# An expert layer: the queue's place for the next up weights, and who splits the second expert's weights first

**Profiler page.** One profiled execution on the slowest core, in us unless ns is written; L12 is line 12 of the kernel. 1 busy time (PEld: TensorE's weight loads), 2 busy tenths in 40 slices (PEclk: granted clock), 3 DMA queues, 4 the chain that ended last, 5 costly groups with the idle time before them and its releaser, 6 DMA issues. The chain is left out here.

```text
span 1048.5 us, 14826 instructions
## 1 busy us (share of the span) xinstructions
PE 799.5 (76%) x3807; PEld 565.2 (54%) x3808; DVE 850.7 (81%) x932; ACT 502.3 (48%) x810; POOL 388.5 (37%) x304
## 2 busy tenths in 40 slices
PE   1127859888999759999999989999515777877774
PEld 1016647666776457866867767777313333433332
DVE  7998979999852038979899897999556999999885
ACT  3333642332202143445463544533126888988884
POOL 3862422443327460225080532410263445432211
PEclk9999879899899868999999999999857889888998
DMA  3327833330023584456675757552284344331111
GB/s 127 97 74 248 276 128 126 126 130 30 1 91 141 212 270 128 169 183 217 203 239 167 244 194 236 175 166 82 102 260 100 91 101 111 90 82 31 41 41 40
DMA packets 66241, 146.00 MB, mean 139 GB/s; under 512 B 7731, under 2 KB 7731, under 8 KB 65907
## 3 DMA queue, kind: packets, MB, share of 16 engines
q1 hardware_dynamic: 54422, 112.68, 32.5%
q0 software_dynamic: 9728, 25.17, 9.5%
q10 hardware_dynamic: 2016, 7.34, 2.3%
HBM read 103.75 MB, written 41.42 MB: 138 GB/s over the span
## 5 line engine op out<-in xcount | busy, mean ns | idle before, releaser
L1004 POOL TENSOR_TENSOR wul<-rawu,wuh 128x704 f32 (+1 forms) x64 | 112.7, 1791 | 215.2 <-ACT wuh L1042 215.0
L1229 PE MATMUL ps_o<-wd,bh 128*128 (+1 forms) x282 | 131.9, 603 | 12.5 <-ACT y_sb L1037 10.3
L1218 PE MATMUL ps<-wuh,ah 128*128 x376 | 129.1, 343 | 6.6 <-POOL wul L1004 4.6
L1218 PE MATMUL ps<-wul,ah 128*128 x376 | 123.6, 329 | 0.0
L1218 PE MATMUL ps<-wuh,al 128*128 x376 | 123.5, 328 | 0.0
L777 PE MATMUL ps_u<-xh,s13h 128*128 128x512 f32 (+1 forms) x192 | 83.7, 436 | 37.0 <-DVE hf L613 19.5
L1545 PE MATMUL ps_i<-wq,xqT 128*128 128x512 bf16 x256 | 76.8, 467 | 34.8 <-DVE pre L1492 33.7
L1229 PEld LDWEIGHTS ps_o<-wd,bh 128*128 128x128 f32 (+1 forms) x282 | 50.5, 193 | 62.1 <-issue 61.8
L777 PE MATMUL ps_u<-xl,s13h 128*128 128x512 f32 (+1 forms) x192 | 81.0, 422 | 0.0
L777 PE MATMUL ps_u<-xh,s13l 128*128 128x512 f32 (+1 forms) x192 | 80.3, 418 | 0.0
L1218 PEld LDWEIGHTS ps<-wuh,ah 128*128 128x128 f32 x376 | 73.2, 195 | 10.0 <-issue 9.7
(11 more groups left out here) (222 smaller groups left out, 2084.9 us busy)
## 6 DMA issues: line engine op xcount, KB each, us to landing
rawu<-w SPq DMA_DIRECT2D x64, 352.0 KB, 3.7
rows_in<-xslots SPq DMA_DIRECT2D x47, 256.0 KB, 3.4
yslots<-y_sb SPq DMA_DIRECT2D x47, 256.0 KB, 3.2
xslots<-zero SPq DMA_DIRECT2D x9, 1280.0 KB, 6.4
k_in<-kT SPq DMA_DIRECT2D x32, 256.0 KB, 3.5
wd<-w SPq DMA_DIRECT2D x32, 256.0 KB, 2.8
piece<-wp SPq DMA_DIRECT2D x16, 512.0 KB, 5.2
raw<-wp ACTq DMA_DIRECT2D x14, 512.0 KB, 4.0
```

The lines of the kernel that those rows point to most:

```text
L1004: pool.tensor_tensor(buffer(wul, n, j), rawu[:, j], f32(buffer(wuh, n, j)), ALU.subtract).then_inc(s["pool_lo"], 1)
L1218: last = pe.matmul(ps[:, p, 0:F], l_[:, p, c], r_, start=(c == 0 and k == 0), stop=(c == CK - 1 and k == 2))
L1229: last = pe.matmul(ps_o[:], bh[0:r, p, f], buffer(wd, n, f)[0:r], start=f == 0, stop=f == FT - 1)
```

**Starting point.**

| what | value |
|---|---|
| median of 3 runs | 1053.3 us (1051.82 to 1054.85) |
| profiled execution | 1050.33 us, span 1048.5 us |
| PE busy | 799.5 us (76%) |
| DVE busy | 850.7 us (81%) |
| ACT busy | 502.3 us (48%) |
| POOL busy | 388.5 us (37%) |
| expert matmuls up (L1218), three groups | 129.1 + 123.6 + 123.5 us |
| expert matmuls down (L1229) | 131.9 us, 12.5 us idle before them |
| 375 to 400 us: PE busy, granted clock | 15.41 us, 0.70 |
| 400 to 450 us: PE busy, granted clock | 50.00 us, 0.98 and 1.00 |
| 450 to 700 us: PE busy | 236.69 of 250 us |

**Task.**

```python
t = x.reshape(-1, 512)                       # 2048 tokens
scores = softmax(t @ gate_w.T)               # 16 experts
weights, indices = top_k(scores, 2)
for e in range(16):                          # w1, w3: 352 x 512, w2: 512 x 352
    w_e = sum(where(indices == e, weights, 0.0), axis=-1)
    y = y + (silu(t @ w1[e].T) * (t @ w3[e].T)) @ w2[e].T * w_e[:, None]
```

**Modification.** In the queue's program for a block, the request for the up weights after block i+2 (with its waits for POOL) moves from the last place to the first, ahead of the rows of block i+3, the store of block i-3, the loads for the second layer and the down weights after block i-2. In ACT's program, the split of the second expert's weights moves from block 0's program, behind `gatev` of block 0, to the prologue, ahead of the rounding `ah` of block 1.

```diff
@@ sync @@
                 def body(i, p, u, part, held, at):
-                    ahead = not (type(i) is int and i >= NBLK - 3)
+                    if not (type(i) is int and i >= NBLK - 3):
+                        when_more(sp, i + 2, turn, up_weights)
                     if not (type(i) is int and i >= NBLK - NROWS):
                         rows_load(i + NROWS, part, False)
                     if not (type(i) is int and i < 3):
...
                     if type(i) is not int or i >= 2:
                         when_more(sp, i - 2, turn_after, down_weights)
-                    if ahead:
-                        when_more(sp, i + 2, turn, up_weights)
@@ scalar @@
                 def body(i, p, u, part, held, at):
                     ahead = not (type(i) is int and i >= NBLK - 2)
-                    if is_first(i):
-                        held[at] = looked_up(i)
                     if ahead:
                         held[at + 1] = looked_up(i + 1)
...
-                    for k in ((at, at + 1) if is_first(i) else (at + 1,)) if ahead else ():
-                        follows, n = held[k]
+                    if ahead:
+                        follows, n = held[at + 1]
                         with act.If(follows > 0):
                             split_up(n)
...
                 a_hi(0, 0, False)
                 split_up(0)
                 exps(0)
+                follows, n = looked_up(0)
+                with act.If(follows > 0):
+                    split_up(n)
                 every_block(act, body)
```

**Outcome.** Slower: a run takes 0.66% more time than it did.

| | before | after |
|---|---|---|
| median | 1053.3 us (12 runs, 1048.99 to 1056.18) | 1060.46 us (12 runs, 1053.9 to 1064.5) |
| ratio, 95% interval | | 1.0066 (1.0045 to 1.0087) |
| profiled execution, span | 1050.33, 1048.5 us | 1056.68, 1054.9 us |

What follows compares the result with a forecast made beforehand. PE was taken to bound the expert stage, busy 327 of 340 us from 400 to 740 us. From 1053.3 us, 3.5 for the first blocks and 4.5 for the steady part came off, giving 1045.3 us, range 1040 to 1052.

Steps and rivals of the forecast that it cites:

- when the rows are needed: Steady part, queue: moved stores and rows may cost something, so 4.5 us was taken of 5 to 6.
- The named way to slower: Queue's head blocks on POOL over a block; ACT's store, PE's `y_sb` or `wd` wait 2 to 3 us; about 1059; slower 0.06.
- the main sum: Whole kernel: 1053.3 - 3.5 - 4.5 = 1045.3 us, with the 1.9 us of waits for `wd` staying.
- First blocks: Prologue to block 2: the earlier second split wins 1.4 us, plus 2 if the clock stays up, about 3.5.
- the first term: Block 2: the third expert's pieces follow about 1.4 us earlier, so it starts at about 393.6; 1.4 us won.
- The clock term: Block 2: matmuls no longer at the lower clock, a block taking 4.0 instead of 6.5 us; 2 us counted.
- Late evictions: Steady part: ACT's waits for `rawu` delay evictions, holding PE 7.8 us; earlier weights win 5 to 6, 4.5 taken.
- The gaps that the prediction listed: PE's gaps at 469, 642 and 681 us (2.4, 1.7, 1.2) should go with the earlier request.
- the further 1: Gaps of second and third in a run of one-block experts, dependent on POOL freeing `rawu`, shrink by perhaps 1 us in all.

**Why the prediction was wrong.**

The forecast was 1045.3 us, a gain of 8; the change lost 7.2 (1060.46 against 1053.3 us, ratio 1.0066). The main cause: the request for the next expert's up weights, moved to the head of the in-order queue, waits there for POOL to release the buffer, and the request for the rows of block i+3 right behind it goes out too late. TensorE waited 14.3 us for rows between 400 and 740 us, where before it waited for none, and the stretch from the up product of block 10 to that of block 46 took 288.9 instead of 279.0 us. Of these 9.9 us, 6.6 are added idle time of TensorE (the rows' waits, less the waits for `y_sb` that went away), and 3.3 are the same matmuls taking longer, at a granted clock of 0.96 instead of 0.99. With the queue's half of the change alone the kernel took 1060.7 us. Putting the rows request back to the front of the changed kernel's queue, ahead of the weights, brought the stretch to 279.07 us and the kernel to 1051.5; putting it last in the kernel before, with the weights where they were, made 1077.3 us and 26.1 us of such waits.

**The step that failed: when the rows are needed.** The prediction saw that the queue would stand still behind POOL when one-block experts follow each other, but set down what stands behind it (rows, stores) as about 1 us off the gain. It did not date the need of the rows. They are asked for three blocks ahead, and PE turns a block's rows one block ahead of its up product, so the slack is at most about two blocks of 7.16 us. Around block 10 the traces give each length, counted from `gatev` of block 10. With the rows request in front of the weights it went out 1.5 us before that point; behind the waiting weights it went out 10.7 us after it, so 12.3 us later, and took 3.8 us to land. PE was free for those rows at 10.0 us and could start at 14.7.

**The named way to slower** gave 1059 us and came close, with half of the mechanism right, the standstill behind POOL; the closeness of the number is luck, as it priced other waits. It looked for the price at the stores and down weights, 2 to 3 us at each of about six blocks. ACT waited 3.0 us in all for stores, `y_sb` held PE for none between 400 and 740 us, and PE waited once for down weights, 3.5 us, where the main sum had left them at 1.9; the rows made four fifths of PE's waits for transfers. The prediction gave slower only 6%, though the length of POOL's subtractions, the landing time and the order of the queue could all be read before.

**First blocks, 3.5 us (1.4 for an earlier block 2, 2 for the clock): right in kind, the first term too large.** From the first rows request to `gatev` of block 10 the change won 2.4 us. As forecast, block 1 slipped and block 2's gap shrank (5.61 to 2.00 us, forecast almost none). But block 2 did not start earlier: counted from the first rows request, the third expert's last piece was rounded at 30.32 us in both kernels, and PE restarted at 32.93 us against 32.94, so the term of 1.4 us came to nothing. The clock term came in: while PE ran block 2, the granted clock was 1.00 instead of 0.59, and block 3's `gatev` followed the rows request 2.4 us sooner. With ACT's half alone, the second expert's split in the prologue and the queue as before, the trace won 2.0 us by another mix (block 2 started 1.1 us earlier and the clock was 0.66 from 393 to 398 us), and the kernel took 1051.8 us, ratio 0.9991 (0.9962 to 1.0021), too little for the times to show.

**Late evictions, 4.5 us: gone, and worth nothing.** The gaps that the prediction listed add up to 5.3 us, or 6.3 with the further 1, and not to 5 to 6. The waits for weights inside ACT's splits fell from 26.5 us between 400 and 740 us to 6.4, and PE's waits for `y_sb` from 7.8 us to none. With the rows back in front they came to 10.9 and 3.1 us, and yet that kernel gained no time from block 10 to 46. The prediction priced gaps one by one as if nothing would fill them; now PE waited 5.9 us for VectorE's `al`, for which it had waited 0.3. VectorE's element-wise work ran while POOL subtracted, and slowed: at block 10 one addition of 1024 columns took 2.52 instead of 1.23 us, a clamp 1.79 instead of 0.43, and ACT waited 5.62 us for VectorE's `piece`. In the kernel before, VectorE had spent 5.34 us of POOL's time there idle, behind the late weights. With POOL's subtraction cut to 32 of 704 columns (the rest of the weights' low part left zero, so the product leaves that part out), the early request with the rows in front did gain: 264.0 against 270.4 us, one run each. That cut also shortens the queue's standstill, so how the lost gain divides between the two stays open.

The Trainium skill, "SBUF — State Buffer", section "Who interferes with whom", says that VectorE and GpSimd share one pair of SBUF ports as an exclusive lock, which concerns VectorE's two-port modes and, against a GpSimd operation that reads SBUF, its operations with two SBUF inputs. The trace agrees on which operations are touched: the two-input addition and the clamp stretched while POOL was at work, and `al`, which reads one operand from PSUM, took 0.68 us in the midst of it. That one of the two stands wholly still for the other is not shown by these rows.

**What to carry to other kernels.**

Before moving a request that can wait to the head of an in-order queue, list all that stands behind it, and for each write down when its consumer needs it, less landing time, in the stretches where the wait is longest. A request with a near need and no long wait goes ahead of it. A gap on the bounding engine is a gain only if nothing else fills it: ask what the other engines did in it, and whether they will now run at the same time. What can be won is near the waits that are there (7.8 us of 340 here), but the loss is the length of the new wait times its count, and has no such limit (26.1 us of waits with the rows last).

**What the runs showed of the hardware.**

While POOL ran its 128x704 subtractions, VectorE's operations with two SBUF inputs and its operations on one SBUF input and a constant took at most two to four times their usual time, by operation: the clamp of 512 columns 0.43 to 1.79 us, the addition of 1024 columns 1.23 to 2.52, the multiply and add of 1022 columns 1.27 to 2.82. POOL's four subtractions stretched too, from 6.6 to 8.2 us. VectorE's reciprocal stayed at 3.34 to 3.35 us throughout. Cutting POOL's subtraction to 32 of 704 columns took VectorE's busy time over the kernel from 850.7 to 828.1 us.

Gaps on TensorE also cost clock. After the wait of 4.62 us for rows, the up matmuls started at 472.74 us and took 0.49 us each until 475.5, then 0.32 again; between 450 and 500 us the granted clock was 0.93, against 0.97 in the kernel before. The three groups of up matmuls took 380.7 us over the kernel instead of 376.2.
